# Cross-attention stream: the keys' preparation moved one batch further ahead

**Trace summary.** How to read it: one execution, slowest core, us unless ns; L and a number is a source line. 1 busy time by engine, 2 the same in 40 slices (tenths; PEclk the granted TensorE clock), 3 DMA queues, 4 the chain that set the end, 5 groups by cost and what they waited for, 6 DMA issues and landing times. The chain is left out here.

```text
span 2926.5 us, 81409 instructions
## 1 busy us (share of the span) xinstructions
PE 2560.6 (87%) x31767; PEld 1898.7 (65%) x31767; DVE 1769.6 (60%) x4548; ACT 1243.4 (42%) x3704; POOL 692.5 (24%) x1487
## 2 busy tenths in 40 slices
PE   6999999989999999999999988848887888766668
PEld 4888888844348999999999972325555555423224
DVE  2777777748864444444444425637777777579954
ACT  2777777740003222232232222246666665332236
POOL 1666666610000000000000000032222222056620
PEclk7999999999999999999999997959999989877879
DMA  2111111132000000000000010011111110000000
GB/s 73 33 30 30 32 31 30 31 145 59 1 6 7 9 14 9 14 8 9 14 8 9 12 40 0 8 41 32 31 32 29 31 30 17 8 1 1 0 8 29
DMA packets 87033, 69.64 MB, mean 24 GB/s; under 512 B 5065, under 2 KB 84433, under 8 KB 85713
## 3 DMA queue, kind: packets, MB, share of 16 engines
q1 hardware_dynamic: 86736, 65.34, 7.3%
HBM read 56.93 MB, written 8.26 MB: 22 GB/s over the span
## 5 line engine op out<-in xcount | busy, mean ns | idle before, releaser
L965 ACT COPY a_v_sb<-banks 128x512 f32<-128x512 f32 x256 | 169.0, 660 | 546.9 <-PE banks L892 546.9
L981 DVE SCALAR_TENSOR_TENSOR a_q_sb<-banks,a_ks_sb 128x512 f32<-128x512 f32 x256 | 177.0, 692 | 267.2 <-PE banks L892 267.2
L892 PE MATMUL banks<-a_xnc_sb,xT_sb 128*64 128x128 f32 x4096 | 269.9, 274 | 7.3 <-DMA a_xnc_sb<-a_xn 6.7
L892 PE MATMUL banks<-a_xnc_sb,a_wv_sb 128*64 128x128 f32 x4096 | 268.6, 273 | 0.0
L935 PE MATMUL banks<-a_out_sb,a_wo_sb 64*128 64x128 f32 x4096 | 261.2, 278 | 0.9 <-DVE a_xc_sb L1002 0.9
L935 PEld LDWEIGHTS banks<-a_out_sb,a_wo_sb 64*128 64x128 f32 x4096 | 238.1, 188 | 9.2 <-DVE a_out_sb L991 1.0
L892 PEld LDWEIGHTS banks<-a_xnc_sb,xT_sb 128*64 128x64 f32 x4096 | 233.6, 138 | 10.0 <-issue 8.3
L1071 POOL COPY e_share_sb<-e_weight_sb 128x32 f32<-128x32 f32 (+1 forms) x8 | 1.6, 211 | 989.5 <-SPq L1026 922.3
L892 PEld LDWEIGHTS banks<-a_xnc_sb,a_wv_sb 128*64 128x64 f32 x4096 | 233.9, 137 | 0.0
L769 PE MATMUL banks<-a_xn_sb,a_wk_sb 128*64 128x512 f32 x1024 | 221.7, 596 | 2.4 <-PEq L96 2.4
L786 DVE SCALAR_TENSOR_TENSOR a_acc_sb<-banks,a_acc_sb 128x512 f32<-128x512 f32 x248 | 171.6, 692 | 41.9 <-PE banks L769 41.9
(11 more groups left out here) (281 smaller groups left out, 5403.3 us busy)
## 6 DMA issues: line engine op xcount, KB each, us to landing
x_raw_sb<-ctx SPq DMA_DIRECT2D x128, 128.0 KB, 2.1
s_raw_sb<-ctx SPq DMA_DIRECT2D x128, 86.0 KB
s_raw_sb<-ctx SPq DMA_DIRECT2D x128, 42.5 KB
a_wo_sb<-a_wo SPq DMA_DIRECT2D x2, 2048.0 KB, 31.9
xT_sb<-xT SPq DMA_DIRECT2D x1, 2048.0 KB, 7.7
a_wk_sb<-a_wk SPq DMA_DIRECT2D x1, 2048.0 KB, 9.2
a_x<-xT_sb SPq DMA_DIRECT2D x1, 2048.0 KB, 13.7
a_xn<-a_xn_sb SPq DMA_DIRECT2D x1, 2048.0 KB, 8.2
```

The lines of the kernel that those rows point to most:

```text
L892: last = pe.matmul(bank[r * LD:(r + 1) * LD, i * LN:(i + 1) * LN], w[:, h * LD:(h + 1) * LD], xnc[k][:, r, :], start=True, stop=True)
L965: act.copy(v[:, :, g * HB:(g + 1) * HB], v_bank[g % 2][:, :].rearrange("p (h n) -> p n h", n=LN)).then_inc(v_kept, 1)
L981: dve.scalar_tensor_tensor(q[:, :, g * HB:(g + 1) * HB], q_bank[g % 2][:, :].rearrange("p (h n) -> p n h", n=LN), 0.0, sums, ALU.max, ALU. ...
```

**Timings so far.**

| what | before |
|---|---|
| profiled execution | 2928.32 us |
| span of its trace | 2926.5 us |
| 300 to 500 us, inside the stream: PE busy | 199.32 of 200 us |
| same stretch: DVE / ACT / POOL busy | 142.43 / 155.18 / 133.21 us |
| same stretch: granted TensorE clock | 1.00 |
| same stretch: PE records | 1231 |
| mean of one L563 (half a batch's normalisation, ACT) | 502 ns |
| mean of one L433, L434, L438 (small operations of `variance`, POOL) | 197, 194, 196 ns |
| mean of one L426 (a copy of the tail, POOL; three a batch) | 213 ns |
| L526 and L527, PE, of one batch (in 200 to 500 us) | 4 x 386 ns and 2 x 379 ns |

**Task.**

```python
x = x + _L0_xattn_ref(ctx_1024, _layernorm(x, axis=-1), gamma_media, beta_media, gamma_lat, beta_lat, Wq, bq, Wkv, bkv, Wo, bo)

def _L0_xattn_ref(x, latents, ...):
    xn = _layernorm(x, gamma_media, beta_media)
    ln = _layernorm(latents, gamma_lat, beta_lat)
    q = ln @ Wq + bq
    kv_input = jnp.concatenate([xn, ln], axis=1)
    kv = kv_input @ Wkv + bkv
    k, v = jnp.split(kv, 2, axis=-1)
    ...
    q = q * DH ** (-0.5)
    sim = jnp.einsum('bhid,bhjd->bhij', q, k)
    attn = jax.nn.softmax(sim, axis=-1)
    out = jnp.einsum('bhij,bhjd->bhid', attn, v)
    out = out.transpose(0, 2, 1, 3).reshape(b, -1, INNER)
    return out @ Wo + bo
```

**Patch.** In each step GpSimd now weights the keys of batch n+3 (n+2 before) and makes rstd and shift of n+4 (n+3 before), the weighting first; ScalarE normalises n+3 (n+2 before); VectorE takes the moments of n+4 (n+3 before). What runs ahead of the loops grows by one batch on each of the three. TensorE's order, the copies of the tails and all buffers stay as they were.

```diff
@@ -449,9 +449,9 @@
                 if inside(n + 2, B):
                     copy_tail(n + 2, (k + 2) % U)
                 if inside(n + 3, B):
-                    variance(n + 3, (k + 3) % U)
-                if inside(n + 2, B):
-                    scale(n + 2, (k + 2) % U)
+                    scale(n + 3, (k + 3) % U)
+                if inside(n + 4, B):
+                    variance(n + 4, (k + 4) % U)
 
             pool.wait_ge(consts_set, 1)
             for n in range(2):
@@ -462,6 +462,8 @@
             scale(0, 0)
             scale(1, 1)
             variance(2, 2)
+            scale(2, 2)
+            variance(3, 3)
             run_steps(pool, step, B, U)
 
         @block.tensor
@@ -589,12 +591,13 @@
                     keep_keys(n + 1, (k + 1) % U)
                 if inside(n, B):
                     exponentials(n, k)
-                if inside(n + 2, B):
-                    normalise(n + 2, (k + 2) % U)
+                if inside(n + 3, B):
+                    normalise(n + 3, (k + 3) % U)
 
             normalise(0, 0)
             keep_keys(0, 0)
             normalise(1, 1)
+            normalise(2, 2)
             run_steps(act, step, B, U)
             step(B, 0)
             step(B + 1, 1)
@@ -672,13 +675,13 @@
 
             def step(n, k):
                 g, j = group(n, k), k % XG
-                if inside(n + 3, B):
-                    moments(n + 3, (k + 3) % U)
-                    await_moments(n + 3)
+                if inside(n + 4, B):
+                    moments(n + 4, (k + 4) % U)
+                    await_moments(n + 4)
                 if inside(n - 1, B):
                     invert(n - 1, (k - 1) % U)
-                if inside(n + 3, B):
-                    mean_variance(n + 3, (k + 3) % U)
+                if inside(n + 4, B):
+                    mean_variance(n + 4, (k + 4) % U)
                 if inside(n - 1, B):
                     normalise_probs(n - 1, (k - 1) % U)
                 if j == 0 and inside(g - 2, NG):
@@ -690,7 +693,7 @@
                 if inside(n - 2, B):
                     keep_mix(n - 2, (k - 2) % U)
 
-            for n in range(3):
+            for n in range(4):
                 moments(n, n)
                 await_moments(n)
                 mean_variance(n, n)
```

**Predicted.** TensorE was taken to bound the cross-attention stream: 0.115 us less a batch over some 120 batches gives 14 us, less about 1 us for the longer prologue, so 2915 us, range 2905 to 2927 us.

**Outcome.** The kernel now needs 0.52% less time.

The changed kernel takes 2912.74 us (median of 6 runs, 2906.35 to 2916.4) against 2927.35 us for the kernel before (6 runs, 2922.83 to 2932.64). The ratio is 0.9948 with a 95% interval of 0.9931 to 0.9964: 14.6 us less. The profiled executions span 2910.3 and 2926.5 us.

The account below looks back on a forecast made before the run.

Parts of the forecast that it names:

- The step of the stream: Cross-attention stream, one batch on TensorE: period falls from 4.24 us to about 4.12 us, 0.115 us less.
- the loop's own gap: TensorE's wait before L526, expected to stay: 0.2 us once in eight batches, about 0.02 us a batch.
- 18.0 us of the weight loads' idle time: TensorE's 53 waits for GpSimd's weighting L445 in about 71 batches; partly hidden behind matmuls, so not counted in full.
- The sum: Whole kernel: 0.115 us less over some 120 batches, 14 us, with about 1 us given back; 2915 us predicted.
- The price of the longer prologue: Ahead of the loop, one more normalisation and weighting: gives back about 1 us.
- The ring through GpSimd and ScalarE: Normalise 1.0, weight 1.12, small operations 0.70 plus three of 0.20, handovers 0.3: about 3.7 us, fitting in 4.12.
- the strongest way to lose: GpSimd's small operations stretch beside VectorE's maxima, about 4.3 us a batch, holding TensorE: 2935 us; chance of slower 0.08.
- The lesser rival: ScalarE's copies of the turned probabilities become the next wait and eat half the gain: 2921 us; no separate chance given.
- the weighting's 1.12 us: GpSimd's L445, multiplying the normalised keys by the layer norm's weights: taken as 1.12 us long.

**Why the prediction was right.**

**The main cause.** Before, TensorE lost about 0.115 us in each batch of the stream because its transposes of the keys waited for GpSimd's weighting of them (the multiplication by the layer norm's weights), and the weighting was late only in the steps in which it met VectorE's scaling of the probabilities and was held up by it. Between 200 and 500 us all 53 weightings that started after the scaling, or less than 0.03 us ahead of it, took about 1.25 us and were followed by a gap; the 18 others took 0.73 us and were followed by none. The change prepares the keys one batch earlier, so a late weighting reaches nobody. Moving VectorE's scaling behind its maxima, out of the weighting's way, with nothing prepared further ahead, gave the same: 2914.36 us, ratio 0.9954 (0.9937 to 0.997), against 0.9948 (0.9931 to 0.9964) for the change.

**The step of the stream.** The prediction expected 4.12 us instead of 4.24 us, bounded by TensorE and by the loop's own gap once in eight batches. Measured: 4.123 us on average over 71 steps, against 4.238 us over 70 steps before. The wait for the weighting fell from 18.0 us in 53 waits to none between 200 and 500 us, and the loop's gap stayed at 0.2 us (10 times). Not counting the 18.0 us of the weight loads' idle time in full was right: the gaps between matmul records add up to 8.2 us in 71 steps, since the rest was hidden by matmuls still running.

**The sum.** 0.115 us by 120 batches gave 14 us, less 1 us of prologue: about 13 us, 2915 us. The medians differ by 14.6 us, and the stream in the two traces by 15.96 us. The price of the longer prologue was the term that it had wrong, by little: TensorE's first record of the stream came 0.52 us later and the turn of the first batch's last probabilities 0.73 us later (75.83 against 75.10 us), but the turn of the ninth batch's came 1.52 us earlier (108.24 against 109.76). The first eight steps gained 2.25 us where 8 x 0.115 is 0.9, and no run isolates why; each of the 119 steps behind them gained 0.117 us.

**The ring through GpSimd and ScalarE.** With the weighting ahead of the statistics, each normalisation waits for small operations of GpSimd that wait for the weighting of the batch before: a ring that must fit into one step. The prediction put normalisation, weighting, small operations and handovers at 3.7 us, under the 4.12 us of a step, and named a longer ring as the strongest way to lose. In the timeline of the changed kernel the normalisation starts at 309.26, the shift of the next batch is ready at 312.92, and the next normalisation starts at 313.37:

```profile
308.69 0.20 POOL L438 TENSOR_TENSOR x_shift_sb<-x_minus_mean_sb,x_rstd_sb 128x2 f32<-128x2 f32 x1
...
309.26 0.89 ACT L565 ACTIVATE x_xhat_sb<-x_raw_sb,x_shift_sb,x_rstd_sb 128x128 f32<-128x128 f32 x2
...
310.31 0.73 POOL L445 TENSOR_TENSOR x_keys_sb<-x_xhat_sb,x_g_row_sb 128x256 f32<-128x256 f32 x1 [0.66 <-ACT x_xhat_sb L565]
...
310.46 1.20 DVE L644 TENSOR_TENSOR x_probs_sb<-x_probs_sb,x_rtotal_sb 128x578 f32<-128x578 f32 x1
...
311.00 0.71 POOL L433 TENSOR_TENSOR x_vareps_sb<-x_meanvar_sb,x_eps_sb 128x2 f32<-128x2 f32 x1
...
312.72 0.20 POOL L438 TENSOR_TENSOR x_shift_sb<-x_minus_mean_sb,x_rstd_sb 128x2 f32<-128x2 f32 x1
...
313.37 0.89 ACT L565 ACTIVATE x_xhat_sb<-x_raw_sb,x_shift_sb,x_rstd_sb 128x128 f32<-128x128 f32 x2
```

That is 3.66 us and 0.45 us of slack; over 200 to 500 us the ring took 3.62 us on average and 3.74 us at most. One of the small operations did stretch: the first one, L433, took 520 ns on average instead of 197. It takes 0.71 us right behind a short weighting, with VectorE's scaling in flight, and 0.19 us behind a long one, so the sum hardly changes. The prediction had looked for the stretch beside VectorE's maxima; it came beside the scaling of the probabilities.

**The lesser rival.** ScalarE's copies of the turned probabilities could have become the next wait and eaten half of the gain. Between 200 and 500 us TensorE never waited for them.

**What the prediction did not see.** It took the weighting's 1.12 us as its length. That was the mean of two cases, 0.73 and about 1.25 us, and the short one alone would have been in time. The prediction was right about what the lead does and did not say why the lead was needed. Changing only GpSimd's order, with no lead, showed the same gap in understanding: a step was expected to stay near 4.23 us, and it took 4.200 us, the kernel 2924.06 us (ratio 0.9973, 0.9964 to 0.9983), since the weighting then was far enough ahead of the scaling to be short in 27 steps of 71 and not in 18 of 71. The keys prepared one batch further ahead with GpSimd's old order took 2911.72 us (0.9931, 0.9914 to 0.9947), so this lead needs no help from the order.

**What to carry to other kernels.**

Where a wait comes in most steps but not in all, split the operation that ends it by duration before costing it: two clusters (0.73 and 1.25 us here) say that something else is in its way, and another engine's start, 0.1 us to either side, tells what. Such a wait can be cured by preparing the data further ahead, which here used up slack in a ring, or by moving the other engine's operation to another place in its step; here the two gave the same time. Measure a bound TensorE by the distances between its records, not by its busy time, which stood at 99.7% with 2.7% of its speed missing.

**What the runs showed of the hardware.**

An elementwise product of VectorE over 128x578 with both inputs in SBUF and one of GpSimd over 128x256 hardly advance side by side: alone they take about 0.73 to 0.75 us each, and the one that was held up took 1.13 to 1.35 us (GpSimd's) or up to 1.32 us (VectorE's). GpSimd's small operations feel it as well: 128x2 took 0.71 instead of 0.19 us behind a scaling in flight, and a copy of 128x33 took 395 ns on average instead of 213. The starts decided who paid, but not quite by their order. In the traces of the kernel before, of the changed one and of the two with only the order or only the lead, GpSimd's was the long one each time that VectorE's started before it or up to 0.030 us behind it (157 times), and the short one each time that VectorE's started 0.031 us or more behind it (131 times). A start 0.06 us earlier on average went with 27 short ones of 71 in place of 18.
